# Adding the mask of the row scores on VectorE, and finding expert slots with narrower one-hot products

## The edit

The row scores are made without the mask; VectorE adds the mask while it copies them from PSUM to a new tile `masked`, and takes the maximum from there. TensorE makes the next tile of scores once the copy is made, not once the maximum is taken.

For the slots, the ranks of tokens above the threshold and of those equal to it are scanned separately, from counts that come in one step. A slot is split into its tile (0 to 2) and its place in the tile (1 to 128). The one-hots compare the place alone, and the token columns are multiplied by the tile that the slot lies in. The first expert's rows are transposed and copied in two parts.

```diff
+                wait(dve, s_max, 4 * b + k - 1)
                 if k == 0:
                     wait(dve, s_split, b)
-                V.tensor_reduce(neg_max[:, t, g], n_banks(b, k)[:, :, 0:J * SK].rearrange("p i (m k) -> p i m k", k=SK),
-                                AX.X, ALU.max, negate=True).then_inc(s_max, 1)
+                    dve.wait_ge(s_mask, T * (b + 1))
+                V.tensor_tensor(masked[:, k % 2], n_banks(b, k)[:, :, 0:J * SK].rearrange("p i (m k) -> p i m k", k=SK),
+                                addend[:, b % 2, t, 0:SK].unsqueeze(1).unsqueeze(1).to_broadcast([P, 2, J, SK]),
+                                ALU.add).then_inc(s_masked, 1)
+                dve.wait_ge(s_masked, 4 * b + k + 1)
+                V.tensor_reduce(neg_max[:, t, g], masked[:, k % 2], AX.X, ALU.max, negate=True).then_inc(s_max, 1)
...
-                    wait(pe, s_max, k - 1 if b == 0 else 4 * b + k)
-                for i in range(2):
-                    mm(banks[:, i, 0:J * SK], ident_bf[:],
-                       addend[:, b % 2, t, 0:SK].unsqueeze(1).to_broadcast([P, J, SK]), stop=False)
+                    wait(pe, s_masked, k - 1 if b == 0 else 4 * b + k)
...
-            link(V.tensor_copy(stats[:, 4:5], small[:, 1:2]))
-            link(V.tensor_tensor(stats[:, 5:6], stats[:, 3:4], stats[:, 2:3], ALU.mult), False)
-            link(V.tensor_tensor_scan(order_of[:], equal[:], zeros_row[:], stats[:, 4:5], ALU.add, ALU.add))
-            link(V.scalar_tensor_tensor(taken[:], order_of[:], stats[:, 5:6], equal[:], ALU.is_le, ALU.mult))
-            link(V.scalar_tensor_tensor(taken[:], taken[:], 1.0, above[:], ALU.mult, ALU.add, accum_out=stats[:, 6:7]))
-            V.tensor_copy(stats_bf[:, 2:3], stats[:, 6:7]).then_inc(counted, 1)
-            dve.wait_ge(summed, 2 + 2 * HALF_ROUNDS)
-            link(V.tensor_copy(stats[:, 7:8], small[:, 0:1]))
-            link(V.tensor_tensor_scan(order_of[:], taken[:], zeros_row[:], stats[:, 7:8], ALU.add, ALU.add))
-            V.tensor_tensor(slot_flat[:], order_of[:], taken[:], ALU.mult).then_inc(counted, 1)
+            link(V.tensor_copy(stats[:, 4:7], small[:, 0:3]))
+            link(V.tensor_tensor(stats[:, 7:8], stats[:, 3:4], stats[:, 2:3], ALU.mult), False)
+            link(V.tensor_tensor_scan(order_of[:], equal[:], zeros_row[:], stats[:, 5:6], ALU.add, ALU.add), False)
+            link(V.tensor_tensor_scan(rank_above[:], above[:], zeros_row[:], stats[:, 6:7], ALU.add, ALU.add))
+            link(V.scalar_tensor_tensor(taken[:], order_of[:], stats[:, 7:8], equal[:], ALU.is_le, ALU.mult), False)
+            link(V.tensor_tensor(rank_above[:], rank_above[:], above[:], ALU.mult))
+            link(V.scalar_tensor_tensor(taken[:], order_of[:], stats[:, 4:5], taken[:], ALU.add, ALU.mult))
+            V.tensor_tensor(slot_flat[:], taken[:], rank_above[:], ALU.add).then_inc(counted, 1)
...
+            def places(slots, of, done):
+                shape = [P, NT, of.stop - of.start, NM + 1]
+                V.tensor_tensor(reach[:, :, of], slots.unsqueeze(3).to_broadcast(shape),
+                                tile_edge[:].unsqueeze(1).unsqueeze(1).to_broadcast(shape), ALU.is_ge).then_inc(e_tiles, 1)
+                dve.wait_ge(e_tiles, done + 1)
+                V.tensor_tensor(place[:, :, of], reach[:, :, of, 1], reach[:, :, of, 2], ALU.add).then_inc(e_tiles, 1)
+                V.tensor_tensor(in_tile[:, :, of], reach[:, :, of, 0:NM], reach[:, :, of, 1:NM + 1], ALU.subtract).then_inc(e_tiles, 1)
+                dve.wait_ge(e_tiles, done + 2)
+                V.scalar_tensor_tensor(place[:, :, of], place[:, :, of], -float(P), slots, ALU.mult, ALU.add).then_inc(e_tiles, 1)
...
+                V.tensor_tensor(info_by_tile[:, par], token_info[:, :, bass.ds(i, 1)].to_broadcast(shape),
+                                in_tile[:, :, bass.ds(i, 1)].rearrange("p t a m -> p t m a").to_broadcast(shape),
+                                ALU.mult).then_inc(s_tiles, 1)
                 for t in range(NT):
-                    V.tensor_scalar(one_hot[:, par, t], slot_number[:], slot_of[:, t, bass.ds(i, 1)], None,
+                    V.tensor_scalar(one_hot[:, par, t], place_number[:], place[:, t, bass.ds(i, 1)], None,
                                     ALU.is_equal).then_inc(s_hot, 1)
...
-                    for m, (at, rows) in enumerate(SLOTS):
-
-                        ins = mm(bank_b[0:rows, 6 * m:6 * m + 6], one_hot[:, par, t, at:at + rows],
-                                 token_info[:, t, bass.ds(i, 1)].rearrange("p a c -> p (a c)"),
-                                 start=t == 0 and m == 0, stop=t == NT - 1)
+                    ins = mm(bank_b[:, 0:6 * NM], one_hot[:, par, t],
+                             info_by_tile[:, par, t].rearrange("p m c -> p (m c)"), start=t == 0, stop=t == NT - 1)
...
-            rows_transposed(0, 0, 0)
+            for m, (at, rows) in enumerate(SLOTS):
+                pe.wait_ge(gathered[0][m], 16)
+                for k, bank in enumerate((bank_a, bank_b)):
+                    to = bank[:, at:at + rows] if m < NM - 1 else small2[:, k * rows:(k + 1) * rows]
+                    ins = tr(to, xe[0:rows, 0, m, k * P:(k + 1) * P], ident[0:rows, 0:rows])
+                if m == NM - 2:
+                    ins.then_inc(p_first, 1)
+            ins.then_inc(p_xe, 1)
```

More of the change, by code:

```diff
@@ L117, in xattn_moe @@
         max_rest = sb("max_rest", [P, T, H])
+        masked = sb("masked", [P, 2, 2, J, SK])
         probs = sb("probs", [P, G, J, 2, S])
@@ L176, in xattn_moe @@
         stats_bf = sb("stats_bf", [P, 4], BF16)
-        slot_flat = sb("slot_flat", [P, P])
+        rank_above = sb("rank_above", [P, P])
+        slot_flat = sb("slot_flat", [P, P], F16)
+        to_position_h = sb("to_position_h", [P, P], F16)
         active = sb("active", [P, 8])
@@ L182, in xattn_moe @@
         order_i = sb("order_i", [1, E + 1], I32)
-        slot_of = sb("slot_of", [P, NT, E + 2])
+        slot_of = sb("slot_of", [P, NT, E])
+        place = sb("place", [P, NT, E + 2])
+        tile_edge = sb("tile_edge", [P, NM + 1])
+        reach = sb("reach", [P, NT, E, NM + 1], BF16)
+        in_tile = sb("in_tile", [P, NT, E + 2, NM], BF16)
+        info_by_tile = sb("info_by_tile", [P, 2, NT, NM, 6], BF16)
         gate_rest = sb("gate_rest", [P, 2, NT, E])
-        slot_number = sb("slot_number", [P, CAP], F16)
+        place_number = sb("place_number", [P, P], F16)
         token_info = sb("token_info", [P, NT, E + 2, 6], BF16)
-        one_hot = sb("one_hot", [P, 2, NT, CAP], BF16)
+        one_hot = sb("one_hot", [P, 2, NT, P], BF16)
         spare_row = sb("spare_row", [P, NM])
@@ L233, in xattn_moe @@
             "ctx_t_ps", "ctx_t_ok", "xn_t_ps", "xn_t_ok", "q_ps", "q_ok", "kv_ps", "k_ok", "v_ok"))
+        s_masked = sem("masked_ok")
         p_n, s_max, s_hi, s_mid, s_split, p_add, e_add = (sem(n) for n in (
@@ L249, in xattn_moe @@
             "gate_pos_ps", "slot_pos_ps", "slot_pos_ok"))
+        p_first, s_tiles, e_tiles = sem("first_rows_t_ps"), sem("info_by_tile_ok"), sem("in_tile_ok")
         s_hot, p_info, e_info, s_calc, s_rows = (sem(n) for n in (
@@ L414, in slot_constants @@
             def slot_constants():
-                nc.gpsimd.iota(slot_number[:], pattern=[[1, CAP]], base=1, channel_multiplier=0, **imprecise).then_inc(pool_const, 1)
+                nc.gpsimd.iota(place_number[:], pattern=[[1, P]], base=1, channel_multiplier=0, **imprecise).then_inc(pool_const, 1)
                 nc.gpsimd.iota(token_info[:, :, :, 0], pattern=[[1, NT], [0, E + 2]], base=0, channel_multiplier=0, **imprecise).then_inc(pool_const, 1)
@@ L420, in slot_constants @@
                 nc.gpsimd.iota(spare_row[:], pattern=[[P, NM]], base=N, channel_multiplier=1, **imprecise).then_inc(pool_const, 1)
-                nc.gpsimd.memset(slot_of[:], 0.0).then_inc(pool_const, 1)
+                nc.gpsimd.iota(tile_edge[:], pattern=[[P, NM + 1]], base=1, channel_multiplier=0, **imprecise).then_inc(pool_const, 1)
             def scale_of(mv, rs, have_mv, added, have_rs, count):
@@ L673, in rows_transposed @@
                 nc.scalar.copy(b1_t[:, par], bank_a[:, CAP:CAP + KF]).then_inc(e_xe, 1)
-            rows_transposed(0, 0)
+            last_at, last_rows = SLOTS[-1]
+            act.wait_ge(p_first, 1)
+            nc.scalar.copy(xe_t[:, 0, 0:last_at], bank_a[:, 0:last_at])
+            nc.scalar.copy(xe_t[:, 1, 0:last_at], bank_b[:, 0:last_at]).then_inc(e_xe, 1)
+            nc.scalar.copy(b1_t[:, 0], bank_a[:, CAP:CAP + KF]).then_inc(e_xe, 1)
+            act.wait_ge(p_xe, 1)
+            nc.scalar.copy(xe_t[:, :, last_at:CAP], small2[:, 0:2 * last_rows].rearrange("p (k r) -> p k r", k=2)).then_inc(e_xe, 1)
             with act.Fori(0, E // 2) as loop:
@@ L994, in between_rounds @@
                     dve.wait_ge(active_sum, 3)
+                    link(V.tensor_copy(to_position_h[:], to_position[:]), False)
```

(60 more changed lines are left out.)

## The program it belongs to

```python
scores = jnp.einsum('bhqd,bhkd->bhqk', q, k) / jnp.sqrt(jnp.float32(HD))
scores = jnp.where(m == 0, jnp.float32(-1000000000.0), scores)
attn = jax.nn.softmax(scores, axis=-1)
out = jnp.einsum('bhqk,bhkd->bhqd', attn, v)
...
top_vals, top_idx = jax.lax.top_k(logits, TOPK)
w = jax.nn.softmax(top_vals, axis=-1)
key_mat = jnp.where(flat_idx[None, :] == jnp.arange(E)[:, None], w_flat[None, :], NEG)
kv, ki = jax.lax.top_k(key_mat, cap)
tok = flat_tok[ki]
xe = x[tok]
h1 = jax.nn.gelu(jnp.einsum('ech,ehf->ecf', xe, W1) + b1[:, None, :], approximate=False)
y = jnp.einsum('ecf,efh->ech', h1, W2) + b2[:, None, :]
out = jnp.zeros_like(x).at[tok.reshape(-1)].add((y * gate[..., None]).reshape(-1, H))
```

## Where the time went without the edit

| what | us |
|---|---|
| median of 3 runs | 305.24 (305.01 to 305.79) |
| the profiled execution, own time | 306.81 |
| its span | 305.0 |
| TensorE busy (matmul) | 232.0 (76%) |
| VectorE busy | 186.7 (61%) |
| ScalarE busy | 67.4 (22%) |
| GpSimd busy | 94.5 (31%) |
| chain that ended last: TensorE | 57% |
| chain that ended last: VectorE | 24% |

### Its profile

The page is one execution under the profiler, slowest core; times in us unless marked ns, Lnnn a source line. Parts: engine busy times, 40 slices in busy tenths (PEclk is TensorE's granted clock), DMA queues, the critical chain, the costliest instruction groups (busy, mean ns, idle before and its releaser), DMA issues.

```text
span 305.0 us, 5239 instructions
## 1 busy us (share of the span) xinstructions
PE 232.0 (76%) x1793; PEld 153.6 (50%) x1793; DVE 186.7 (61%) x650; ACT 67.4 (22%) x143; POOL 94.5 (31%) x150
## 2 busy tenths in 40 slices
PE   1999879999899899899996997421121677999950
PEld 0846446466575666564763665220010565686830
DVE  5385555966965957759457466378899761026162
ACT  2114234043223241340420320000000003442200
POOL 2844010641621424406106115300000047224662
PEclk9999999999999999999997596755555555999995
DMA  7433000130420600400302104120008913201410
GB/s 221 115 107 94 20 2 0 52 113 0 133 63 2 193 2 0 141 0 8 134 0 101 39 3 138 63 75 0 1 1 266 319 42 82 87 18 57 120 43 27
DMA packets 19960, 21.96 MB, mean 72 GB/s; under 512 B 3902, under 2 KB 18492, under 8 KB 19932
## 3 DMA queue, kind: packets, MB, share of 16 engines
q1 hardware_dynamic: 17564, 17.15, 17.7%
q0 software_dynamic: 1136, 3.28, 3.7%
q10 hardware_dynamic: 1232, 1.18, 1.2%
HBM read 11.25 MB, written 10.35 MB: 71 GB/s over the span
## 4 chain that ended last, share of the span: by engine, by line
PE 57%; DVE 24%; issue 6%; POOL 6%; DMA 3%; ACT 2%; SPq 0%; DVEq 0%; POOLq 0%; ACTq 0%
PE bank_a L1157 17%; PE t_ps L1157 14%; PE n_ps L1157 12%; PE bank_b L1157 10%; DVE junk L1021 5%; DVE neg_max L770 2%; DVE k_quads L759 2%; DVE recip_rows L789 2%; POOL out L524 2%; DMA ctx_in<-in_ctx 2%; DVE z L821 1%; PE bank_b L1160 1%; PE bank_a L1160 1%; POOL rs_y L533 1%; DVE candidates L1029 1%
## 5 line engine op out<-in xcount | busy, mean ns | idle before, releaser
L602 ACT ACTIVATE probs<-t_ps 77x512 f32<-77x512 f32 x64 | 32.7, 591 | 48.5 <-PE t_ps L1157 48.5
L789 DVE RECIPROCAL recip_rows<-bank_b 128x256 f32<-128x256 f32 x15 | 26.4, 1757 | 23.4 <-PE bank_b L1157 20.0
L426 POOL TENSOR_TENSOR rs<-mv,eps 128x2 f32<-128x2 f32 x16 | 3.7, 232 | 113.0 <-DVE mv L811 78.5
L770 DVE TENSOR_REDUCE neg_max<-n_ps 128x8 f32<-128x616 f32 x30 | 23.7, 790 | 14.7 <-PE n_ps L1157 14.7
L1157 PE MATMUL n_ps<-k_quads,q_t 64*128 64x308 f32 x120 | 24.1, 479 | 0.5 <-DVE q_t L747 0.5
L501 POOL DMA_INDIRECT xe<-z_table,source_row x6 | 6.4, 1061 | 50.7 <-DVE target_row L1097 49.5
L1157 PE MATMUL t_ps<-xe_t,w_sb 128*128 128x320 f32 x64 | 20.2, 479 | 1.0 <-ACT b_t L673 1.0
L1157 PE MATMUL n_ps<-counts,same_expert 128*128 128x3 bf16 x16 | 3.0, 187 | 22.5 <-DVE junk L1021 22.5
L1157 PE MATMUL t_ps<-q_t,k_quads 32*77 32x256 f32 x256 | 18.6, 406 | 0.0
L1157 PE MATMUL t_ps<-addend_t,add_rows_of 125*77 125x256 bf16 x128 | 17.6, 283 | 0.7 <-ACT addend_t L635 0.5
L1157 PE MATMUL n_ps<-w_sb,probs 128*128 128x256 f32 (+1 forms) x96 | 18.0, 382 | 0.0
(11 more groups left out here) (259 smaller groups left out, 464.4 us busy)
## 6 DMA issues: line engine op xcount, KB each, us to landing
w_sb<-in_L_ffn_W SPq DMA_DIRECT2D x4, 1024.0 KB, 9.3
x_in<-in_x SPq DMA_DIRECT2D x8, 256.0 KB, 2.9
z_table<-z SPq DMA_DIRECT2D x8, 256.0 KB, 2.2
state_table<-z SPq DMA_DIRECT2D x8, 256.0 KB, 2.6
state_table<-x_beta SPq DMA_DIRECT2D x8, 256.0 KB, 2.8
out<-base SPq DMA_DIRECT2D x8, 256.0 KB, 3.0
state_table<-state_rows SPq DMA_DIRECT2D x1, 640.0 KB, 3.2
mask_in<-in_mask_BxSxS_ik SPq DMA_DIRECT2D x8, 77.0 KB, 3.1
```

The lines of the kernel that those rows point to most:

```text
L426: nc.gpsimd.tensor_tensor(rs[:], mv[:, :, 1], eps[:], ALU.add).then_inc(added, 1)
L602: nc.scalar.activation(probs[0:SK, g, j].rearrange("k s q -> k (s q)"), t_ps[0:SK, j], ACT.Exp).then_inc(e_exp, 1)
L770: V.tensor_reduce(neg_max[:, t, g], n_banks(b, k)[:, :, 0:J * SK].rearrange("p i (m k) -> p i m k", k=SK), AX.X, ALU.max, negate=True).the ...
L789: V.reciprocal(recip_rows[:], bank[:, S:2 * S]).then_inc(s_recip, 1)
```

## Expected

It took VectorE to bound each batch from reciprocal to addend and TensorE the rest. From 305.2 us, +11.5 us for attention and -4.2 us for slots gave 312.5 us; likeliest 312 us, range 306 to 317.

## Measured

Change in run time: +7.7%.

The changed kernel takes 329.12 us (median of 4 runs, 327.32 to 331.8); the kernel before took 305.51 us beside it (4 runs). The ratio is 1.0775, with a 95% interval of 1.0681 to 1.087. The ratios here leave out executions more than 1.5% above the fastest of the same kernel, so they can differ from the quotient of the medians. The profiled execution took 330.67 us, its span is 328.9 us.

A forecast was written before the change was run, and what follows sets the result against it.

The forecast's parts named there:

- The rest of the loop, 15.09 us, is TensorE's: Attention batch outside VectorE's stretch from reciprocal to addend: TensorE sets its 15.09 us, of which 0.2 us is credited as saved.
- 0.2 us credited for the missing products: Rest of an attention batch: two pairs of identity products, 0.88 us, leave TensorE, but only 0.2 us is counted as gain.
- +1.4 us net a batch: Steady attention batch: +1.6 us for VectorE's added passes, less 0.2 us for products taken off TensorE.
- Two more passes of 0.79 us: Attention, from reciprocal to finished addend: an extra VectorE pass before each of two maxima, +1.6 us on the path.
- +11.5 us for the whole of attention: All attention batches: +10 us over seven steps of +1.4 us, and +1.5 us for the first batch.
- The slots, -4.2 us forecast: Slot stage to first expert product: -2.4 us for products, -0.3 us for slot numbers, -1.5 us for row tiles going ahead.
- -2.4 us forecast: First expert's slot map: 48 products taking 4.76 us become 16, estimated at 2.3 us.
- -1.5 us forecast: Last gather's landing to first expert product, 2.8 us: two of three row tiles go ahead of that landing.
- -0.3 us forecast: Slot numbers: the shorter way to them about pays for the new place and tile arithmetic, -0.3 us.
- The way to the other side: Attention: VectorE's idle time absorbs all passes, TensorE saves 0.88 us in each of eight batches; 294 us, faster given 0.17.

## Review

### Why the prediction was wrong

The forecast was 312 us, in a range of 306 to 317; the kernel took 329.12 us. The main cause of the loss is TensorE's clock. Because VectorE now needs 7.57 us instead of 5.94 us from a batch's reciprocal (of the softmax sums) to its addend, TensorE waits there, its granted clock falls from 2.4 to 1.2 GHz for some 7 to 10 us of each batch, and products of that time take up to twice as long (eight of them 1.91 us for 1.05). Filling TensorE's three waits with products that nobody reads, with VectorE unchanged, held the clock at 2.4 GHz in all steady batches and brought the kernel from 329.12 to 310.36 us: the clock costs 18.8 us of the loss.

The step that failed is the one on the rest of a batch, outside VectorE's stretch from reciprocal to addend: "The rest of the loop, 15.09 us, is TensorE's", less 0.2 us credited for the missing products, so +1.4 us net a batch. It took TensorE's work as going at the full clock whatever happened ahead of it. At the full clock the step is right: with the gaps filled a batch took 22.58 us, 15.02 us of it outside that stretch, and 1.55 us more than the 21.03 us before. Without the filling it took 25.1 to 26.1 us. The trace of the kernel before showed a granted clock of 2.4 GHz through the steady batches, in which TensorE waited for at most 0.62 us at a time. It also showed a wait of 1.96 us that ended at 164.00 us, near the end of attention, and right behind it some 10 us at 1.2 GHz (a mean of 0.74 of the full clock from 160 to 180 us). Whether a longer wait would bring the low clock into the batches should have been asked there, and was not.

The Trainium skill has this pattern: "TensorE: Matmul & The Clock Gate", section "HAM oscillation — how this bites in real kernels", tells of a kernel in which TensorE waits in each turn of its loop and goes back to half clock in each. In that the trace agrees: the four steady batches after run at a mean granted clock of 0.86, 0.80, 0.86 and 0.80. The waits that the Trainium skill tells of there are for transfers and longer than the 0.85 and 1.74 us here; that shorter ones can do it is the finding of this trace.

Point by point:

- Two more passes of 0.79 us lie on the path from the reciprocal to the addend, +1.6 us forecast: right, 5.94 us became 7.57 us.
- +11.5 us for the whole of attention, at the full clock: right in mechanism, somewhat too much. With the gaps filled the kernel took 310.4 us, and with the slots changed but the mask back on TensorE 300.3 us: 10.1 us. In the traces the search, the stage behind attention, began 7.5 us later with the gaps filled than in the kernel before. A steady batch grew by 1.55 us, but the last one shrank, from 21.11 us at a mean clock of 0.76 to 19.63 us at 0.91: there the filling took away low clock that the kernel before has too.
- The slots, -4.2 us forecast: right in mechanism and nearly in size. The products that find the first expert's rows fell from 4.76 to 2.55 us (-2.4 us forecast), the way from the last gathered rows to the first expert product from 2.82 to 1.46 us (-1.5 us forecast), and from the last counts to the first one-hot it was 4.54 us for 4.70 us (-0.3 us forecast). Together 3.7 us in the trace; with the slots changed and the mask back on TensorE the kernel took 300.26 us, where the kernel before took 306.42 us beside it and 305.51 us beside the changed kernel.
- The way to the other side, VectorE's idle time absorbing the passes: it did not happen. The idle time of VectorE lay elsewhere in the batch (ahead of the second head group's reciprocal, 2.16 us before and 4.79 us after), not in the stretch where the passes were put.

The sum of what was measured: -5.2 us for the slots (300.26 against 305.51), +10.1 us for VectorE's path, +18.8 us for the clock, 23.6 us together. These are differences of medians, partly from different chips; the traces put them at -3.7, +7.5 and +19.9 us. Taking the products off TensorE is not what made the clock fall: with all identity products put back and VectorE's pass kept, the kernel took 331.4 us and the clock still fell in every batch.

### What to carry to other kernels

Moving work from the busiest engine to a less busy one pays only where the receiving engine has its idle time; read the stretch, not the shares. When a change makes TensorE wait longer, price the wait and then ask whether the granted clock will hold, because the work behind the wait can take twice as long, as here. A cheap test of that is to fill the wait with products that nobody reads: if the kernel gets faster by more work, the clock was the cost.

### What the runs showed of the hardware that was not expected

- A short wait can cost far more than its length. In the changed kernel 0.85 us and 1.74 us of idle time in a stretch of 4.5 us were followed by 7 to 10 us at 1.2 GHz, during most of which TensorE was busy without a pause. With two of three waits filled, a single wait of 1.08 us was followed by about 3 us at 1.2 GHz. In the kernel before, a wait of 1.96 us was followed by about 10 us.
- The same wait does not always have the same effect. With the mask of two tiles on VectorE and of two on TensorE, three of the steady batches kept 2.4 GHz and took 21.45 to 21.56 us, and the one between them spent some 13 us at 1.2 GHz and took 28.1 us; the wait ahead of the transposition of `z` was 1.15 us in the one that fell and 1.18 us in one that held. With two of three waits filled, the third was 1.08 to 1.20 us in the four batches in which the clock fell and 1.09 us in one in which it held. What tells them apart was not found.
- Shifting VectorE against GpSimd lengthened a pass that the edit did not touch. With the mask of two tiles on VectorE and of two on TensorE, two normalisations of 256 elements took 1.35 us together where they took 0.72 us before, and the slowest single one 1.03 us against a median of 0.41 us, while GpSimd ran a 512-element addition. The Trainium skill's "GPSIMD Engine Reference", section "1. Specifications", says that GpSimd shares its interfaces to SBUF with VectorE and that there is contention when VectorE's instruction runs in a 2-port mode or has two inputs in SBUF. The longer pass beside GpSimd's fits that, but the trace does not show in which mode it ran, and no run took it apart.
